# Order of transfers in the opening stage of an attention and feed-forward block: weight reloads ahead of the store, the fourth x behind two reloads

**Profiler page.** How to read it: one execution, slowest core, us unless ns; L and a number is a source line. 1 busy time by engine, 2 the same in 40 slices (tenths; PEclk the granted TensorE clock), 3 DMA queues, 4 the chain that set the end, 5 groups by cost and what they waited for, 6 DMA issues and landing times.

```text
span 1512.5 us, 28047 instructions
## 1 busy us (share of the span) xinstructions
PE 1487.8 (98%) x7572; PEld 1084.7 (72%) x7572; DVE 1186.4 (78%) x3008; ACT 862.4 (57%) x1954; POOL 456.7 (30%) x584
## 2 busy tenths in 40 slices
PE   6989999999999999999999999999999999999997
PEld 6866676676766766766767666766668888878886
DVE  7688998998999989989989999999976653444413
ACT  4566676676776776766766676776742422222212
POOL 0034443443444444434434444544420000000000
PEclk9999999999999999999999999999999999999999
DMA  8733223223223233232234233232132210010000
GB/s 285 275 95 91 75 66 98 67 72 94 66 79 87 66 80 85 67 99 66 75 90 129 68 84 102 69 91 76 53 102 84 69 56 1 1 55 0 28 0 28
DMA packets 109962, 120.08 MB, mean 79 GB/s; under 512 B 36945, under 2 KB 79825, under 8 KB 109905
## 3 DMA queue, kind: packets, MB, share of 16 engines
q1 hardware_dynamic: 109616, 118.58, 27.6%
q10 hardware_dynamic: 288, 0.79, 0.2%
HBM read 97.30 MB, written 21.95 MB: 79 GB/s over the span
## 4 chain that ended last, share of the span: by engine, by line
PE 95%; DVE 2%; DMA 1%; SPq 1%; issue 0%; ACT 0%; DVEq 0%
PE banks L431 17%; PE banks L433 16%; PE banks L432 16%; PE banks L534 15%; PE banks L520 14%; PE banks L543 4%; PE banks L509 2%; PE banks L512 2%; PE banks L511 2%; PE banks L513 2%; PE banks L510 2%; PE banks L565 1%; DMA x_all<-x_dram 1%; PE banks L555 1%; PE banks L452 1%; DMA wr_in<-wq_ropeT_dram 0%
## 5 line engine op out<-in xcount | busy, mean ns | idle before, releaser
L838 ACT ACTIVATE prob_t<-banks 128x512 f32<-128x512 f32 x512 | 306.1, 598 | 202.4 <-PE banks L520 202.1
L882 ACT ACTIVATE prob<-banks,negmax 128x512 f32<-128x512 f32 x512 | 353.1, 690 | 85.2 <-DVE negmax L1344 49.9
L1344 DVE TENSOR_REDUCE negmax<-banks 128x1 f32<-128x512 f32 x512 | 348.7, 685 | 53.9 <-PE banks L433 49.5
L966 POOL TENSOR_TENSOR w_neg<-below,w_neg 128x256 f32<-128x256 f32 x384 | 320.5, 835 | 125.2 <-DVE w_pos L1083 95.8
L520 PE MATMUL banks<-ident,prob 128*128 128x128 f32 x2048 | 306.4, 272 | 1.8 <-ACT prob_t L838 1.8
L520 PEld LDWEIGHTS banks<-ident,prob 128*128 128x128 f32 x2048 | 254.3, 140 | 70.5 <-issue 2.4
L431 PE MATMUL banks<-kv_lo,qe_hi 128*128 (+1 forms) x512 | 252.3, 493 | 1.1 <-DVE qe_lo L1032 1.1
L534 PE MATMUL banks<-prob_t,c_now 128*64 128x512 f32 x1024 | 233.8, 598 | 0.5 <-ACT prob_t L838 0.2
L433 PE MATMUL banks<-kv_hi,qe_hi 128*128 (+1 forms) x512 | 200.9, 392 | 0.0
L432 PE MATMUL banks<-kv_hi,qe_lo 128*128 (+1 forms) x512 | 200.6, 392 | 0.0
L966 POOL TENSOR_TENSOR w_neg<-below,minus 128x256 f32<-128x256 f32 x64 | 47.4, 740 | 504.1 <-DVE above L1073 504.1
(11 more groups left out here) (144 smaller groups left out, 2198.1 us busy)
## 6 DMA issues: line engine op xcount, KB each, us to landing
m_now<-m_rows SPq DMA_DIRECT2D x64, 512.0 KB, 3.4
inv_sum<-inv_row SPq DMA_DIRECT2D x128, 128.0 KB, 3.0
m_rows<-m_st SPq DMA_DIRECT2D x16, 512.0 KB, 4.6
w_in<-w_ffn_dram SPq DMA_DIRECT2D x64, 128.0 KB, 2.8
c_now<-c_rows SPq DMA_DIRECT2D x64, 128.0 KB, 4.0
dq<-w_out SPq DMA_DIRECT2D x64, 128.0 KB, 2.6
dq_in<-dq SPq DMA_DIRECT2D x22, 256.0 KB, 2.8
wn_in<-wq_nope_dram SPq DMA_DIRECT2D x16, 256.0 KB, 4.0
```

The source lines that it names most:

```text
L838: act.activation(m["prob_t"][:, u, s, :, t * P:(t + 1) * P], bank(4 + tau % 2).rearrange("p (j q) -> p j q", j=TB), ACT.Copy).then_inc(pro ...
L882: act.activation(m["prob"][:, tau, :], bank(tau % 4), ACT.Exp, bias=m["negmax"][:, tau:tau + 1], accum_out=m["rowsum"][:, u, tau:tau + 1]) ...
L966: pool.tensor_tensor(m["w_neg"][:, :], m["below"][:, i, :], m["minus1"][:, :] if i == 0 else m["w_neg"][:, :], ALU.add).then_inc(pool_step, 1)
L1344: dve.tensor_reduce(m["negmax"][:, tau:tau + 1], bank(tau % 4), AX_X, ALU.max, negate=True).then_inc(max_done, 1)
```

**Old kernel.**

| | us |
|---|---|
| median of 3 runs (lowest to highest) | 1517.48 (1514.43 to 1519.92) |
| the profiled execution's own time | 1514.31 |
| its span | 1512.5 |
| TensorE busy in the span | 1487.8 (98%) |
| VectorE busy | 1186.4 (78%) |
| ScalarE busy | 862.4 (57%) |
| GpSimd busy | 456.7 (30%) |
| share of TensorE in the chain that ended last | 95% |

**Task.**

```python
def attn(h):                                   # h = layernorm(x)
    q_c = h @ Wq_c.T + bq_c                    # 192
    q = (q_c @ Wq_up.T + bq_up)                # 32 heads x (128 + 64)
    kv = h @ Wkv_c.T + bkv_c                   # 64 | 64 rope, shared by the heads
    kvu = kv_nope @ Wkv_up.T + bkv_up          # 32 heads x (128 k | 128 v)
    k = concat([k_nope, broadcast(k_rope)])
    attn = softmax(q @ k.T / sqrt(192))
    o = attn @ v
    return sum over heads of (o @ Wo.T), + bo
x = x + layernorm(attn(layernorm(x)))
# feed-forward with weights quantised to NF4 in blocks of 64 and dequantised
dq1, dq2, dq3 = (nf4_quant_dequant(w) for w in (w1, w2, w3))
x = x + layernorm((silu(x_n @ dq1.T) * (x_n @ dq2.T)) @ dq3.T)     # x_n = layernorm(x)
```

**Change tried.** The SP queue's order in the opening stage. In `reload_heads` the three loads of a slot's next weights are issued ahead of the store of the slot's finished matrix, with the wait on `mh_split` now in front of the loads; the store keeps its own wait on the same value. The load of the fourth batch's x, with its two waits, stands behind the reloads of slots 0 and 1 in place of ahead of them. The transfers, their sizes and the other engines' programs are the same.

```diff
             load_heads(0, 2)
             load_heads(0, 3)
             load_x(2)
-            sp.wait_ge(wsplit, 2)
-            load_x(3)
-
             def store_m(b, i):
                 p = HP * b + i
                 sp.wait_ge(mh_split, p + 1)
@@
             def reload_heads(b, slots=range(HP)):
                 for i in slots:
+                    if b < B:
+                        sp.wait_ge(mh_split, HP * (b - 1) + i + 1)
+                        load_heads(b, i)
                     store_m(b - 1, i)
-                    if b < B:
-                        load_heads(b, i)
@@
             reload_heads(1, range(0, 2))
+            sp.wait_ge(wsplit, 2)
+            load_x(3)
             sp.wait_ge(ln_done, 2 * TB)
             load_chunk(0, 0)
             reload_heads(1, range(2, HP))
```

**Forecast.** The prediction took TensorE to bound the first 80 us and subtracted its two waits for reloaded weights, with nothing added for stores or x: 1517.5 - 1.6 = 1515.9 us, range 1512.0 to 1519.5.

**Effect.** The kernel needs nearly the same time, 0.19% less.

| | kernel before | changed kernel |
|---|---|---|
| median of 22 runs, us | 1515.87 | 1513.75 |
| lowest to highest | 1513.84 to 1520.58 | 1512.90 to 1514.47 |
| mean | 1516.66 | 1513.71 |
| profiled execution: time, span | 1514.31, 1512.5 | 1513.71, 1511.9 |

The ratio is 0.9981, with a 95% interval of 0.9974 to 0.9988: faster by 0.19%, 2.1 us in the median and 2.9 us in the mean. I split the 22 times of before at 1518 us: fifteen go from 1513.84 to 1517.48, with a mean of 1515.27, and seven from 1518.42 to 1520.58, the upper group, with a mean of 1519.64. There is no wide gap between the two in these times alone; what sets them apart is TensorE's clock, as the experiments show. The changed kernel has no execution above 1514.47 us.

A forecast was written before the change was run, and what follows sets the result against it.

The forecast's parts named there:

- What bounds the stage: First 80 us: TensorE bounds, almost never idle; its two waits for loaded head weights, 1.6 us, should vanish.
- How early the weights come: SP queue, slots 0 and 1: both reloads go out about 4 us earlier, more than either wait (0.9 us at the longest).
- Stores behind the weights: Later stores go out about 1.5 us later; 1.5 + 8.3 is under the 14 us slot reuse, so no wait.
- The fourth batch's x: SP queue: its load, now behind both reloads, is wanted only a batch later, so nothing is added there.
- The size: Whole kernel: 1.6 us less, 1515.9 us, a tenth of a per cent; within 0.3% given chance 0.88.
- the start of the sum: Time of the kernel before, 1517.5 us, from which the 1.6 us of waits was subtracted.

**Why the prediction was right, and what its sum left out.**

The change is faster by 0.19% (ratio 0.9981, interval 0.9974 to 0.9988; median 1513.75 us against 1515.87). The main cause is that two waits of TensorE for reloaded weights, at 31.8 and 34.5 us, are gone, because the reloads went out more than 6 us earlier, and with them a fall of TensorE's clock behind the waits that comes in about a quarter of the executions of the kernel before (15 of 63 lie above 1518 us). Moving only the fourth batch's x behind the first two reloads gave the whole gain, 1513.56 us and a ratio of 0.9981.

- **What bounds the stage.** The prediction called TensorE the bound, with 1.6 us of waits for weights that could be won. That held: in the changed kernel's trace these waits are zero and the chain from 16 to 77 us is TensorE's own work, so no other engine took their place.
- **How early the weights come.** It put the reloads about 4 us earlier; slot 0's last load went out 6.2 us earlier (18.89 in place of 25.08 us) and slot 1's 6.6 us (21.15 in place of 27.71). Either is more than the wait. The load also took 4.9 us to land in place of 7.6. A megabyte of x was under way ahead of it in both orders (the third batch's now, the fourth's before); what no longer stood ahead is the 512 KB store. With the x alone moved and the store still in front the same load took 6.1 us, so the store's place is worth about 1.2 us; the rest of the difference is not explained. In the changed kernel that megabyte landed at 22.3 us and the slot's three loads behind it at 22.9, 23.2 and 23.8 us. The Trainium skill, "DMA: Bandwidth & Descriptors", section on queues, rings and completion order, says that each DMA engine consumes a queue's descriptors in ring order; these landing times agree with it.
- **Stores behind the weights.** It held that the later stores would make nobody wait. That held: from the second batch's first projection to the last batch's transposes near 80 us TensorE took 43.5 us in both profiles, and the full change (1513.75 us) and the x alone moved (1513.56 us) can't be told apart.
- **The fourth batch's x.** It held that it would not come too late. It was issued at 22.40 us in place of 22.6, because what holds it is the landing of the third batch's x.
- **The size.** The sum was 1.6 us of waits, and the time expected 1515.9 us, 2.15 us above the measured 1513.75. 1.6 us of that come from the start of the sum, the median of three runs (1517.48 us), one of which was of the upper group; 22 runs gave 1515.87 us. The other 0.5 us is the gain, 2.1 us in the median in place of 1.6. In the two profiles, where neither has a fall of the clock between 24 and 110 us, the stretch from 31 to 36 us became 1.97 us shorter, so the waits were sized about right. The range stated, 1512.0 to 1519.5 us, was over three times as wide as the gain, and the missing term is the clock. The seven executions of before above 1518 us average 4.37 us more than the others; 7/22 x 4.37 = 1.4 us of the 2.9 us by which the mean fell. That leaves 1.56 us for the lower fifteen, but that this equals the forecast is partly luck, as those fifteen are hardly all undisturbed: of 33 other executions of before below 1518 us, 26 have a mean clock of 0.996 to 0.998. With the x alone moved the mean fell by 2.7 us, but the executions at 0.999 by only 0.7 (1513.88 to 1513.18 us, six of each). How the gain divides between the waits and the clock is therefore not settled; on these figures the waits by themselves are 0.7 to 1.6 us of the mean.
- **Why the upper group is the clock.** In 41 executions of the kernel before the granted clock, averaged over the whole execution, is 0.994 or 0.995 in all eight above 1518 us and 0.996 or more in all others; in the 44 executions with the full change or one part of it alone it is never below 0.997. One execution of the unchanged kernel took 1518.47 us with only 0.9 us of waits for weights, but with a granted clock of 0.50 (1.2 GHz) from about 35 to 42 us, behind those waits; another took 1514.42 us with 1.9 us of waits and full clock. With 1 MB more put ahead of the reloads the waits grew by 1.3 us in all, the clock stood at 0.50 for about ten microseconds behind them, and the median grew by 6.0 us. With idle matmuls in front of the late weights, which then came no earlier, none of ten executions was above 1517.21 us, against 3 of 15 above 1518 of the unchanged kernel. The profiles and the mean clocks show the mechanism; the last is few executions and supports it. The Trainium skill, "TensorE: Matmul & The Clock Gate", section on HAM oscillation, describes matmuls behind a DMA wait of about 3 to 5 us running at the lower of the two clocks. This case shows the same behind 2.9 us in one wait, and also behind 0.9 us in two, far shorter than the page's; here the measurement decides.
- **What hid it.** The two profiles differ by only 0.6 us, as the spacing of TensorE's matmuls went from 0.43 to 0.23 us at about 23.1 us in the changed kernel's execution and at about 20.9 us in that of before. That took back 1.2 of the 1.97 us won between 31 and 36 us. The Trainium skill, "TensorE: Matmul & The Clock Gate", section "What's actually happening", says that the number of slow matmuls at a start differs from run to run; the traces agree, with spacings of 0.43 us lasting 2.2 us longer in one of two executions with the same instructions on TensorE. The kernel before hid such differences in its waits: in two of its profiles TensorE reached the transposes at 30.51 and at 30.77 us, waited 1.9 and 1.6 us, and began the second matrix at 35.21 and at 35.18 us. So 1.6 us is what the waits are worth with an early start; with a late one they are shorter, and there is less to win.
- **The other part of the change.** The weights ahead of the store by themselves gave 1514.19 us and a ratio of 0.9988 (0.9978 to 0.9997), with 0.25 us of wait left. So either part removes nearly all of the same waits and they don't add up; the x gives the larger margin, with slot 0's weights landed 6 us ahead of their use.

What stays open is the other fall of the clock, at 92 to 100 us. It was seen behind the first in the 1518.47 us execution, but also without it: with only the x moved and no wait for weights at all, and with the waits filled by idle matmuls, where it lasted 6 to 7 us and cost 2.8 us against an execution of before that ran alike up to 94 us. It probably makes the executions of before with a mean clock of 0.996 to 0.998, but none of those was profiled. A mean clock of 0.998 or less came in 34 of 41 executions of before, in 8 of 10 with the waits filled, and in 19 of 44 with the full change or one part of it alone. So part of the gain may be that this fall comes less often when the weights come early; no run here says why it would. It wasn't tried either why the clock falls behind the same waits in one execution and not in another.

**What to carry to other kernels.**

On an in-order queue, put the transfer that is wanted first ahead of one that is wanted a batch later and that itself waits for a landing: here moving one load, with its wait, carried the whole gain. A short wait of TensorE is priced at more than its length if the clock can fall behind it, so look at the spread of the times, and profile an execution of each group, before the sum is made from one fast profile. Weights that came just in time gave 1514.19 us and weights with 6 us to spare 1513.56; the intervals of the two overlap, so that the margin is worth having is likely and not shown.

**What the runs showed of the hardware that was not expected.**

- Waits of 0.19 and 0.68 us (0.9 in all) within 2.7 us were followed by about 7 us at 1.2 GHz in one execution; in another, 1.9 us of waits were not.
- The upper group that this makes, up to 1520.58 us, is 7 of 22 executions (15 of 63 with the later runs) on a kernel whose TensorE is 98% busy, and it went away when the waits did: the range of 22 runs shrank from 6.7 to 1.6 us.
- TensorE sat idle for 1.1 and 1.8 us shortly before 94 us in two executions that were alike up to there. In one the clock then fell for 6 to 7 us, in the other it stayed up, and the first took 2.8 us more.
- A load of 128 KB took 7.6 us to land with a megabyte and a 512 KB store issued 2.5 and 2.0 us before it, and 4.9 us with a megabyte issued 2.3 us before it and the store behind.
